# Projections from unsplit fp32 weights and activations in a two-layer delta-rule attention kernel

**Profile.** One profiled execution on the slowest core, in us unless ns is written; L12 is line 12 of the kernel. 1 busy time (PEld: TensorE's weight loads), 2 busy tenths in 40 slices (PEclk: granted clock), 3 DMA queues, 4 the chain that ended last, 5 costly groups with the idle time before them and its releaser, 6 DMA issues. The chain is left out here.

```text
span 1248.0 us, 21987 instructions; the slowest of 8 cores (1228.9 to 1248.0 us)
## 1 busy us (share of the span) xinstructions
PE 977.7 (78%) x7236; PEld 823.0 (66%) x7236; DVE 957.8 (77%) x1917; ACT 751.1 (60%) x2199; POOL 464.6 (37%) x625
## 2 busy tenths in 40 slices
PE   4759745689889989998886657845789789788786
PEld 3545534477778877787786546634677677677675
DVE  8795976589888988887764868566888788789574
ACT  3647864476676668676653454344767666865742
POOL 1173000565166507650221009207533842951020
PEclk9979877699999999998988687886899899989888
DMA  6764331743663355353430376426355344544530
GB/s 176 194 165 117 106 131 55 186 132 117 165 159 112 117 166 154 124 184 93 127 95 5 142 207 167 129 90 179 100 185 179 101 140 157 166 118 127 143 98 9
DMA packets 197280, 165.93 MB, mean 133 GB/s; under 512 B 101584, under 2 KB 168016, under 8 KB 195792
## 3 DMA queue, kind: packets, MB, share of 16 engines
q1 hardware_dynamic: 180272, 156.14, 43.6%
q10 hardware_dynamic: 16896, 8.39, 2.3%
HBM read 119.54 MB, written 44.92 MB: 132 GB/s over the span
## 5 line engine op out<-in xcount | busy, mean ns | idle before, releaser
L1951 POOL TENSOR_TENSOR fac_l<-den_l,powers 128x4 f32<-128x4 f32 x48 | 47.8, 1008 | 245.5 <-DVE den_l L1887 245.4
L1146 POOL TENSOR_TENSOR late_t_l<-late_t_l,late_step_l 128x30 f32<-128x30 f32 (+9 forms) x180 | 114.2, 635 | 14.1
L1144 POOL TENSOR_TENSOR late_step_l<-late_k,late_t_l 128x30 f32<-128x30 f32 (+9 forms) x180 | 108.0, 600 | 13.0
L286 DVE SCALAR_TENSOR_TENSOR v_all_l<-pj_l,taps_l,v_all_l 128x511 f32<-128x511 f32 x144 | 107.0, 743 | 7.4 <-ACT v_all_l L269 4.0
L1943 POOL TENSOR_TENSOR qd_l<-q_all_l,row_runs_l 128x512 f32<-128x512 f32 x40 | 53.2, 1352 | 148.3 <-PE kk_l L1441 137.3
L260 PE MATMUL pj_l<-x_high,w_high_l 128*128 128x512 f32 (+2 forms) x240 | 101.2, 421 | 7.9 <-DVE q_all_l L286 4.0
L1548 PE MATMUL gb_l<-vn_l,X_l 128*128 128x128 f32 x512 | 75.3, 306 | 22.0 <-DVE vn_l L1859 14.6
L1589 PE MATMUL gb_l<-wo_l,gT_l 128*128 128x256 f32 x384 | 89.6, 384 | 2.8 <-ACT Z_l L1743 2.7
L260 PE MATMUL pj_l<-x_high,w_low_l 128*128 128x512 f32 (+2 forms) x240 | 90.1, 375 | 1.3 <-DVE W_l L1841 1.0
L260 PE MATMUL pj_l<-x_low,w_high_l 128*128 128x512 f32 (+2 forms) x240 | 90.2, 376 | 0.0
L1897 DVE SCALAR_TENSOR_TENSOR x<-gb_l,fac_l,x 128x256 f32<-128x256 f32 x192 | 77.4, 476 | 14.5 <-POOL fac_l L1951 14.0
(11 more groups left out here) (233 smaller groups left out, 2858.8 us busy)
## 6 DMA issues: line engine op xcount, KB each, us to landing
w_raw_l<-in_wx SPq DMA_DIRECT2D x28, 640.0 KB, 4.7
row_gains_l<-rows_dram SPq DMA_DIRECT2D x32, 512.0 KB, 6.3
row_runs_l<-rows_dram SPq DMA_DIRECT2D x32, 512.0 KB, 7.7
zT_l<-z_dram SPq DMA_DIRECT2D x24, 512.0 KB, 5.2
k_dram<-keys_l ACTq DMA_DIRECT2D x32, 256.0 KB, 3.3
kk_dram<-key_kkS_l SPq DMA_DIRECT2D x32, 256.0 KB, 3.1
z_dram<-z_out_l SPq DMA_DIRECT2D x32, 256.0 KB, 2.8
kT_l<-k_dram SPq DMA_DIRECT2D x32, 256.0 KB, 3.4
```

The costliest lines, as they stand in the source:

```text
L286: self.nc.vector.scalar_tensor_tensor(out, src, self.taps[:, a, t, i:i + 1], out, ALU.mult, ALU.add).then_inc(self.tap if i else self.conv ...
L1144: ops.tensor_tensor(prod, bcast(K[:, j, j + 1:], 2, j), bcast(t[:, j, 0:j], 1, below), ALU.mult).then_inc(solve, 1)
L1146: ops.tensor_tensor(t[:, j + 1:, 0:j], t[:, j + 1:, 0:j], prod, ALU.subtract).then_inc(solve, 1)
```

**Starting point.**

| | before |
|---|---|
| span of the slowest core | 1248.0 us (all: 1228.9 to 1248.0) |
| TensorE matmul busy | 977.7 us, 78% |
| VectorE busy | 957.8 us, 77% |
| ScalarE busy | 751.1 us, 60% |
| GpSimd busy | 464.6 us, 37% |
| mean granted TensorE clock, slowest core | 0.882 |
| mean granted TensorE clock, 160 to 200 us (first heads of the first layer) | 0.70 |
| filter steps of v on VectorE in the main stages (L286) | 144 of 743 ns |
| low parts of head weights on VectorE (L238) | 28 of 985 ns and 28 of 797 ns |
| high parts of head weights on ScalarE (L231) | 56, median 734 ns |

**Reference program.**

```python
xn = layernorm(x)                             # x: 4 x 512 x 256, fp32
x = x + attn0(xn) + moe_ffn(xn)               # 6 experts, 2 chosen for a sequence
xn = layernorm(x)
x = x + attn1(xn) + lut_ffn(xn)               # weights looked up in a table of 16

def attn(x):                                  # 16 key heads, 32 value heads, 128 wide
    q, k, v, z = x @ W                        # 256 -> 2048, 2048, 4096, 4096
    q, k, v = silu(causal_conv4(q, k, v))
    beta, g = sigmoid(x @ Wb), -exp(A_log) * softplus(x @ Wa + dt_bias)
    q, k = l2norm(q) * 128 ** -0.5, l2norm(k)
    for t in range(T):                        # a state of 128 x 128 for each value head
        S = S * exp(g[t]); u = (v[t] - k[t] @ S) * beta[t]
        S = S + outer(k[t], u); o[t] = q[t] @ S
    return (rmsnorm(o) * silu(z)) @ W_out     # gate before the norm in attn1
```

**Change tried.** Weights and activations are no longer split. A projection is one fp32 matmul for each half of the contraction. The room of the split parts goes to more weights: three heads' in a ring, all key weights at once. The first four heads go round eight PSUM banks in the order in which those come free, and ScalarE's SiLU of a head's values is moved into the next head. x is turned straight into the one tile, half by VectorE and half by ScalarE. The indices of the table are loaded four slices ahead instead of two, in a tile of their own.

```diff
-        self.w_raw = sb("w_raw", [P, KD, PROJS, P])
-        self.w_high = sb("w_high", [P, KD, PROJS, P], F32R)
-        self.w_low = sb("w_low", [P, KD, PROJS, P], F32R)
+        self.w = sb("w", [P, WEIGHT_RING, KD, PROJS, P])
...
     def load_weights(self, sp, a):
-        done = a - self.first - self.split_before
-        if done >= self.held:
-            sp.wait_ge(self.w_low_ok, 2 * (done - self.held + 1))
-        sp.dma_start(self.w_raw[a % self.held], self.d[f"wx{self.L}"][a]).then_inc(self.w_in[done % 2], 16)
+        done = a - self.first - WEIGHT_RING
+        if done >= 0:
+            sp.wait_ge(self.proj_mm, PROJS * (done + 1))
+        sp.dma_start(self.w[:, a % WEIGHT_RING, :, :, :], self.d[f"wx{self.L}"][a]).then_inc(self.w_in[a % WEIGHT_RING], 16)
...
-    def split_high(self, act, a, lo, hi):
-
-        done = a - self.first - self.split_before
-        act.wait_ge(self.w_in[done % 2], 16 * (done // 2 + 1))
-
-        if a - self.first >= self.held:
-            act.wait_ge(self.proj_mm, PROJS * (a - self.first - self.held) + (PROJS if lo == 0 else LAST_Z))
-        self.nc.scalar.activation(self.w_high[a % self.held][:, :, lo:hi, :], self.w_raw[a % self.held][:, :, lo:hi, :],
-                                  ACT.Copy).then_inc(self.w_high_ok, 1)
-
-    def split_low(self, dve, a, lo, hi):
-        done = a - self.first - self.split_before
-        dve.wait_ge(self.w_high_ok, 2 * done + (2 if lo == 0 else 1))
-        at = a % self.held
-        self.nc.vector.tensor_tensor(self.w_low[at][:, :, lo:hi, :], self.w_raw[at][:, :, lo:hi, :],
-                                     self.w_high[at][:, :, lo:hi, :].bitcast(F32), ALU.subtract).then_inc(self.w_low_ok, 1)
-
-    def project(self, pe, a, t, k, terms=(0, 1, 2)):
-
-        if k == 0 and terms[0] == 0:
-            split = a - self.first - self.split_before
-            if split >= 0:
-                pe.wait_ge(self.w_low_ok, 2 * split + (2 if t < CONVS else 1))
-
-            if self.made(a, t) >= self.banks:
-                r, n = divmod(self.made(a, t) - self.banks, PROJS)
+    def project(self, pe, a, t, k):
+
+        if k == 0:
+            if t == ORDER[0] and a - self.first >= self.held:
+                pe.wait_ge(self.w_in[a % WEIGHT_RING], 16 * self.loads(a))
+
+            if self.made(a, t) >= len(self.banks):
+                r, n = divmod(self.made(a, t) - len(self.banks), PROJS)
                 before = ORDER[n]
                 if before < CONVS:
                     pe.wait_ge(self.conved, CONVS * r + before + 1)
                 else:
                     pe.wait_ge(self.z_silu, GROUPS * r + before - CONVS + 1)
         at = HALO + self.start(t) - self.lead(t)
-        high, low = self.w_high[a % self.held], self.w_low[a % self.held]
-        pairs = ((high, self.m.x_high), (high, self.m.x_low), (low, self.m.x_high))
-        for n in terms:
-            wt, xt = pairs[n]
-            ins = self.nc.tensor.matmul(self.bank(a, t)[:, 0:HALO + SEQ - at], wt[:, k, t, :], xt[:, k, at:],
-                                        start=(k == 0 and n == 0), stop=(k == KD - 1 and n == 2))
-        if k == KD - 1 and terms[-1] == 2:
+        ins = self.nc.tensor.matmul(self.bank(a, t)[:, 0:HALO + SEQ - at], self.w[:, a % WEIGHT_RING, k, t, :],
+                                    self.m.xT[:, k, at:], start=(k == 0), stop=(k == KD - 1))
+        if k == KD - 1:
...
-        wk = sb("wk", [P, 2, LANE, KD, P])
-        wk_high = sb("wk_high", [P, 2, LANE, KD, P], F32R)
-        wk_low = sb("wk_low", [P, 2, LANE, KD, P], F32R)
+        wk = sb("wk", [P, HGROUPS, LANE, KD, P])
...
+        free_from = (0, 1, 4, 7) + ((2, 3, 5, 6) if L == 0 else (5, 2, 3, 6))
+        heads = HeadProjections(nc, m, L, d, tiles, sem, [bk[:, i, :] for i in free_from], first=0, held=0)
...
                 def project(h):
-                    if h == 0:
-                        pe.wait_ge(low_ok, KD)
-                    pe.wait_ge(wk_low_ok, h // LANE + 1)
+                    G, b = divmod(h, LANE)
+                    if b == 0:
+                        pe.wait_ge(wk_in[G], 16)
 
                     if h >= 2:
                         pe.wait_ge(key_conved, h - 1)
-                    G, b = divmod(h, LANE)
-                    terms = ((wk_high, m.x_high), (wk_high, m.x_low), (wk_low, m.x_high))
                     for k in range(KD):
-                        for n, (wt, xt) in enumerate(terms):
-                            ins = nc.tensor.matmul(pk[:, h % 2, :], wt[:, G % 2, b, k, :], xt[:, k, HALO:],
-                                                   start=(k == 0 and n == 0), stop=(k == KD - 1 and n == 2))
+                        ins = nc.tensor.matmul(pk[:, h % 2, :], wk[:, G, b, k, :], xnT[:, k, :],
+                                               start=(k == 0), stop=(k == KD - 1))
...
+                pe.wait_ge(key_conved, KHEADS)
+                pe.wait_ge(kk_cp, KHEADS)
                 for a in range(LANE):
-                    for n, t in enumerate(ORDER):
-                        if a == 0 and L == 0 and n >= 3:
-                            pe.wait_ge(sum_ok, n - 2)
-                        if a == 0 and L == 1:
+                    for t in ORDER:
+                        at = free_from[heads.made(a, t)] if heads.made(a, t) < len(free_from) else None
+                        if L == 0 and at in (5, 6):
+                            pe.wait_ge(sum_ok, at - 4)
+                        if L == 1 and at == 2:
                             pe.wait_ge(hT_ok, NF)
-                            if n == 4:
-                                pe.wait_ge(lut_sum, 1)
+                        if L == 1 and at == 6:
+                            pe.wait_ge(lut_sum, 1)
                         for k in range(KD):
                             heads.project(pe, a, t, k)
...
                     heads.begin_conv(act, a, 0)
+                    if a > 0:
+                        heads.silu_conv(act, a - 1, 1)
                     heads.silu_z(act, a, 1)
-                    if a == 0:
-                        act.wait_ge(k_mm, KHEADS)
-                    heads.split_high(act, a + 1, CONVS, PROJS)
-                    for t in range(1, CONVS):
-                        heads.begin_conv(act, a, t)
-                    heads.split_high(act, a + 1, 0, CONVS)
-                    for t in range(CONVS):
-                        heads.silu_conv(act, a, t)
+                    heads.begin_conv(act, a, 1)
+                    if a > 0:
+                        heads.silu_conv(act, a - 1, 2)
+                    heads.begin_conv(act, a, 2)
+                    heads.silu_conv(act, a, 0)
                     if a == BLOCKS_OUT[L]:
                         transpose_blocks(0)
+                for t in range(1, CONVS):
+                    heads.silu_conv(act, LANE - 1, t)
...
-                    heads.convolve(dve, a, 0)
-                    if a == 0:
-                        dve.wait_ge(k_mm, KHEADS)
-                    heads.split_low(dve, a + 1, CONVS, PROJS)
-                    for t in range(1, CONVS):
+                    for t in range(CONVS):
                         heads.convolve(dve, a, t)
-                    heads.split_low(dve, a + 1, 0, CONVS)
...
-        heads = HeadProjections(nc, m, L, d, tiles, sem, ps("pj", [P, 2, SEQ]), first=LANE)
+        pj = ps("pj", [P, 2, SEQ])
+        heads = HeadProjections(nc, m, L, d, tiles, sem, [pj[:, i, :] for i in range(2)], first=LANE, held=HELD)
...
-                    fill(2, range(1))
-                    fill(2, range(1, KD), (0, 1))
+                    fill(2)
                     pe.wait_ge(w_blocks_in, 64 * (it + 1))
                     pe.wait_ge(w_up, 4 * (it + 1))
-                    fill(2, range(1, KD), (2,))
...
-        m.x_high = sb("x_high", [P, KD, HALO + SEQ], F32R)
-        m.x_low = sb("x_low", [P, KD, HALO + SEQ], F32R)
+        m.xT = sb("xT", [P, KD, HALO + SEQ])
```

More of the change, by code:

```diff
@@ L62 @@
 BLOCKS_OUT = (0, 2)
+WEIGHT_RING = 3
+HELD = 2
+IDX_RING = 4
 LN_EPS, NORM_EPS, RMS_EPS = 1e-5, 1e-6, 1e-6
@@ L94, in __init__ @@
         self.lut, self.step = sb("lut", [P, LUT]), sb("lut_step", [P, PAIRS])
-        self.lut_in, self.idx_in, self.stored = sem("lut_in"), [sem("idx_in_0"), sem("idx_in_1")], [sem("slice_out_0"), sem("slice_out_1")]
+        self.lut_in, self.stored = sem("lut_in"), [sem("slice_out_0"), sem("slice_out_1")]
+        self.idx_in = [sem(f"idx_in_{i}") for i in range(IDX_RING)]
         self.step_ok, self.bits_ok, self.top_ok, self.pairs_ok, self.merged = (sem(x) for x in (
@@ L107, in load @@
     def load(self, sp, d, s):
[L108 to L111, removed]
+        if s >= IDX_RING:
+            sp.wait_ge(self.bits_ok, 3 * (s - IDX_RING + 1))
+            sp.wait_ge(self.top_ok, s - IDX_RING + 1)
+        sp.dma_start(self.idx[:, s % IDX_RING, 0:self.width(s)],
+                     d["idx"][:, self.columns(s)]).then_inc(self.idx_in[s % IDX_RING], 16)
     def store(self, sp, m, s):
```

(106 more changed lines are left out.)

30 lines of the change are left out of this document (5 added, 25 removed).

**Effect.** New time over old: 0.9524, so faster.

The kernel after takes 1190.74 us (median of 4 runs, 1185.83 to 1191.33), the kernel before in the same job 1250.59 us. The ratio is 0.9524 (95% interval 0.9476 to 0.9571): 59.9 us less, where 22 less were forecast.

The account below looks back on a forecast made before the run. TensorE was taken to bound the main stages. Main stages +18, first heads -17 and -13, keys -10 gave -22 us, about 1229 us, range 1200 to 1262.

Parts of the forecast that it names:

- the ring: Prologue, first four heads: without splits and with eight banks, a head falls from 12.0 to 8.7 us, about 13 us a layer.
- an early start: First layer's prologue: head 0 starts early, saving some 4 us.
- the step that failed: Main stages: TensorE bounds and little idle time takes the extra work, +15 us in the first layer, +3 us in the second.
- The added TensorE time: Main stages: a projection goes from 1.38 to about 1.75 us; +1.8 us a step in layer one, about +1 in two.
- The relief of VectorE and ScalarE: Main stages: VectorE loses 1.8 us of splitting a step, ScalarE about 1.4 us; no gain was counted for it.
- Keys: Key projections lose four splits on each engine and the split of x, about 5 us a layer, -10 us in all.
- partly eaten: Key stages: longer matmuls take back part of the saving of about 5 us a layer; no size given.
- The rival that was named: Main stages show all added TensorE time (34 us), prologue clock stays low, nothing won: about 1275 us; slower by over 1%, 0.18.

**Why the direction was right and the size wrong.**

**The main cause.** More than half of the gain comes from breaking a ring in the prologue: ScalarE's copy, VectorE's subtraction, TensorE's projection, ScalarE's and VectorE's filter steps, through which each of the first four heads of a layer went. With the splits put back there alone (TensorE waiting for them, eight banks kept) the kernel took 1223.5 us instead of 1190.74, and the two stages of the first heads 47.4 and 42.9 us instead of 28.8 and 28.2: 33.3 us of the 59.9. In the trace before, TensorE waited 23.1 us for these subtractions between 160 and 216 us and 12.2 us in the second layer's stage.

**First heads: the ring was right, the size partly luck.** The forecast let a head fall from 12.0 us to 8.7 by TensorE's pace, 3.3 us times four, with 4 us for an early start: 17 us, and 13 us in the second layer. Measured were 18.1 and 15.1 us. But 12.0 us was the shortest of the three distances between heads before; the next two were 14.2 and 13.3 us:

```profile
193.34 0.69 ACT L269 ACTIVATE q_all_l<-bk_l,taps_l 128x512 f32<-128x512 f32 x1 [2.74 <-PE bk_l L260]
...
206.61 0.69 ACT L269 ACTIVATE q_all_l<-bk_l,taps_l 128x512 f32<-128x512 f32 x1 [2.74 <-PE bk_l L260]
```

Afterwards they were 7.3, 6.4 and 9.1 us: VectorE, busy 26.1 of the stage's 29.5 us with filter steps of 6.7 us a head, and in the third distance ScalarE's wait of 4.6 us for a store of z, set them, not TensorE's pace. TensorE's own pace was slower than forecast, 44 matmul records in 21.87 us or 9.9 us a head of 20 records; it did not show because 36 of the stage's 80 records, head 0 and most of head 1, stood ahead of 165.69 us, when VectorE had hardly begun. The granted clock in the stage rose from 0.74 to 0.85. So the saving was 5.6 us on each of three distances, where the forecast had 3.3 us on four and 4 more. Five banks instead of eight made these stages 7.2 us longer and the whole 2.4 us (1193.11 us).

**Main stages: the step that failed.** The forecast put +15 us in the first layer and +3 us in the second, on the ground that TensorE, busy 211 of 230 us in the first, bounds the stage, that only little idle time could take the extra, and that the work taken off VectorE and ScalarE gives nothing back. Measured were -1.6 and -16.3 us, 36 us from the forecast; the forecast of the whole missed by 38. Both halves of the step were wrong.

The added TensorE time was sized about rightly (+0.33 us a projection against +0.37) but not its effect. In the kernel before, with one fp32 matmul in place of three fp32r ones in these stages alone, the splits kept and a step's third projection set ahead of a wait, the time did not move: ratio 1.0002 (0.9977 to 1.0027). By the medians over the cores TensorE was busy 11.7 us longer in the first 12 steps of the first layer, which took 4.3 us more, and 8.0 us longer in the second, which took 1.8 us less. The likely reading is that the projections are filling, set by program order in gaps that steps of ScalarE and VectorE leave, and a longer filling meets a later wait that has shrunk: TensorE's idle time fell by 6.3 and 10.0 us on the slowest cores. How much of it was paid by the moved projection or by the clock, which rose by 0.01 on these cores, was not isolated.

The relief of VectorE and ScalarE was worth more than nothing. With the splits put back on them in these stages and TensorE not waiting for the result, the kernel took 1202.50 us, 11.8 more, and the stages 12.0 more. With the copies of ScalarE alone put back it took 1194.47 us, which does not decide how the 12 us divide between the engines. That leaves 6 us of the 17.9 (the two main stages take 779.7 us with the fp32 form in the kernel before, 773.1 with the splits back in the kernel after, 6.6 us apart). These two differ in several things: TensorE's waits for split weights, of which the trace before shows 3.7 us in the second layer, and the earlier weight loads. They were not taken apart. Nor was the clock, which rose in the second layer from 0.94 to 0.98 and stood at 0.95 with the splits back; whether it is a cause or a consequence of the shorter waits no run shows.

**Keys: forecast -10 us, measured +0.8 (+2.9 and -2.1).** The forecast took 5 us a layer off for the splits of key weights and of x, without a price for the longer matmuls. The splits went, but VectorE's waits for ScalarE's first filter step of a key rose. The groups of VectorE's filter steps for the keys show 9.4 us before, and 19.6 us after:

```profile
L1016 DVE SCALAR_TENSOR_TENSOR keys_l<-bk_l,key_taps_l,keys_l 128x511 f32<-128x511 f32 (+2 forms) x96 | 71.2, 747 | 11.8 <-ACT keys_l L751 9.4
```

```profile
L959 DVE SCALAR_TENSOR_TENSOR keys_l<-bk_l,key_taps_l,keys_l 128x511 f32<-128x511 f32 (+2 forms) x96 | 71.2, 747 | 22.0 <-ACT keys_l L713 19.6
```

The likely reading: with two banks a key's projection, ScalarE's step and VectorE's filter follow one another, so that a longer matmul shows, and what the forecast called "partly eaten" was eaten whole. No run isolates this.

**Decoding: -7 us, not forecast.** The forecast had no term for the four slices of table indices loaded ahead, though the trace before had a wait of VectorE of 10.6 us for the third slice. After, the wait is gone; with two slices put back it was 7.4 us again and the stage 4.2 us longer, with no difference in the whole that could be told (1191.15 us). The misses in the keys (10.8 us too hopeful) and in the decoding (7 us not counted) largely offset each other, so that the miss of the whole is that of the main stages.

**The rival that was named**, every added microsecond of TensorE showing in the main stages and the clock staying at its lower level in the prologue, 1275 us, did not come about in either part.

**What to carry to other kernels.**

A matmul that serves as filling between dependent steps should be priced by a run or by the wait behind it, not by the engine's busy share: here TensorE, 92% busy, took in 11.7 us more for 4.3 us of length, and where it was 84% busy it took in 8.0 us more for none. Operand preparation on other engines costs most where it lies in a ring with the matmul that needs it, so look for stages in which one item takes far longer than its busiest engine's work on it (12.0 to 14.2 us a head against 8.5 us of VectorE, 6.7 of filter steps and 1.8 of subtractions), and take the average over the items, not the first. And read each side edit of a diff against the longest wait of its own stage.

**What the runs showed of the hardware that was not expected.**

The denser TensorE stream did not lower the granted clock. In the first layer's 12 steps, with eight cores at it and TensorE busy 331.5 of 347.7 us the mean grant was 0.98, close to the upper level of 2.4 GHz, and higher than the 0.96 before; the stage with the long waits had 0.74, a mix of both levels, and 0.85 once the waits were gone. Over whole profiled executions the slowest core's grant was 0.882 with TensorE idle for 270.3 us (before), 0.895 with 253.3 (fp32 form in the main stages), 0.906 with 219.6 (splits back in the prologues) and 0.916 with 198.7 (after). The order is not strict: with the splits back in the main stages it was 0.908 with 203.0 us idle. No run changes the one without the other.
